# A selective scan with DMA-laid diagonals, and its C products split between TensorE with ScalarE and GpSimd

## What was changed

The multiplication by B becomes, for all 16 states, a product of TensorE with a diagonal, and the diagonals are made by DMA: the B columns are scattered to the diagonals of a zeroed DRAM tensor, four states at a time, and loaded back 128 x 2048 wide. The scaling of the turned data by ScalarE and GpSimd and the diagonals written by ScalarE go. The multiplication by C is done for eleven states by GpSimd; for the other five TensorE turns the states onto token partitions in a side bank, ScalarE scales them from PSUM by the column of C, and TensorE adds them to the sum by a product with the identity. The split of the rows into bf16 parts, with its small products, goes, and the C products of VectorE go. The softplus works in SBUF and not in a PSUM bank. The orders of all engines are written anew (not shown). The zeroing of the DRAM tensor runs once, ahead of the first image. The core of the diff:

```diff
@@ constants of the scan
-POOL_C = (0, 1, 2, 4, 5, 6, 8, 9, 10, 12, 13, 14)
-DVE_C = tuple(n for n in range(NS) if n not in POOL_C)
-DIAGONAL = (2, 6, 10, 14)
-SCALED = tuple(n for n in range(NS) if n not in DIAGONAL)
-POOL_PIECES = {0: (3,), 1: (2, 3), 3: (3,), 4: (2, 3), 5: (3,), 7: (2, 3), 8: (2, 3), 9: (3,), 11: (2, 3), 12: (3,), 13: (2, 3), 15: (2, 3)}
-BY_POOL = tuple((n, j) for n in SCALED for j in range(4) if j in POOL_PIECES.get(n, ()))
-BY_ACT = tuple((n, j) for n in SCALED for j in range(4) if j not in POOL_PIECES.get(n, ()))
-SUMS = ((0, 1, 2, 4, 3, 5, 6, 8, 7, 9, 10, 11, 12, 13, 15, 14),
-        (0, 1, 2, 4, 3, 6, 5, 8, 7, 9, 10, 11, 12, 13, 14, 15),
-        (0, 1, 2, 3, 4, 5, 6, 8, 7, 9, 10, 11, 13, 12, 14, 15))
+ACT_C = (2, 5, 8, 11, 14)
+POOL_C = tuple(n for n in range(NS) if n not in ACT_C)
 BLOCKS = NT * K4
-RC = 4
+RC = 5
 HS = 6
+HR = 4
 N4 = T // 128
+PARTS4 = 4
+GROUPS = NS // PARTS4
+ROWS44 = 2 * NS + DTR
...
@@ in selective_scan
+    def diagonal_rows(b, g):
+
+        return bass.AP(spread.tensor, spread[b % 2, g, 0, 0:1].offset,
+                       [[N4 * 128 * PARTS4 + PARTS4, 128], [128 * PARTS4, N4], [1, PARTS4]])
+
+    aside_no = numbers(ASIDE_USES, 9 + N4 * len(ACT_C))
+
+    def aside(b, what):
+        return m.ps[:, ASIDE + aside_no[b, what] % 2, :]
 
...
@@ VectorE
-            def times_c(b, n):
-                if not exists(b):
-                    return
-                g = NS * b + n
-                dve.wait_ge(at["scanned"], N2 * (g + 1))
-                dve.wait_ge(at["saved"], g + 1)
-                dve.wait_ge(at["c_mm"], nth(b, n, DVE_C) + 1)
-                out = three(hs[:, g % HS, :])
-                each = m.ps[:, CB:CB + 1, :].broadcast_to([128, N2, T])
-                nc.vector.tensor_tensor(out, out, each, ALU.mult).then_inc(at["hc_ready"], 1)
-
             def correct(b, t):
                 if not exists(b):
                     return
-                u = N2 * b + t
-                dve.wait_ge(at["sp_act"], 5 * u + 4)
-                if u:
-                    dve.wait_ge(at["sp_pool"], 3 * u - 1)
-                nc.vector.scalar_tensor_tensor(sp_e, sp_w, 1.0, m.ps[:, AH, :], ALU.subtract,
-                                               ALU.subtract).then_inc(at["sp_dve"], 1)
+                dve.wait_ge(at["sp_act"], 3 * (N2 * b + t) + 2)
+                nc.vector.scalar_tensor_tensor(sp_e, sp_w, 1.0, sp_e, ALU.subtract, ALU.subtract).then_inc(at["sp_less"], 1)
 
             for k in range(1, K4):
                 nc.vector.tensor_tensor(dsk[:, 0, :], dsk[:, 0, :], dsk[:, k, :], ALU.add).then_inc(at["ds_summed"], 1)
...
@@ TensorE
             def turn_back(b, n, t):
                 if not exists(b):
@@ -1600,31 +1587,49 @@
                 v = N2 * (NS * b + n) + t
                 if v >= N2:
                     pe.wait_ge(at["scanned"], v - N2 + 1)
-                if n in DIAGONAL:
-                    no = nth(b, n, DIAGONAL)
-                    pe.wait_ge(at["diag_out"], N4 * (no + 1))
-                    pe.wait_ge(at["turn_out"], (N4 + 1) * (b + 1))
-                    for j in range(N4):
-                        ins = nc.tensor.matmul(bank(b, n, t)[:, j * 128:(j + 1) * 128], turned[b % 2][:, j, t * 128:(t + 1) * 128],
-                                               diagonals[no % 2][:, j, :], start=True, stop=True)
-                    ins.then_inc(at["back_mm"], 1)
-                    return
-                pe.wait_ge(at["scaled_act"], pieces_of(b, n, BY_ACT))
-                if n in POOL_PIECES:
-                    pe.wait_ge(at["scaled_pool"], pieces_of(b, n, BY_POOL))
+                if n == 0 and t == 0:
+                    pe.wait_ge(at["aside_out"], max(taken(b, f"turn{j}") for j in range(N4)))
+                group = GROUPS * b + n // PARTS4
+                if n % PARTS4 == 0 and t == 0:
+                    pe.wait_ge(at[D_IN[group % 2]], 16 * (group // 2 + 1))
                 for j in range(N4):
-                    ins = nc.tensor.transpose(bank(b, n, t)[:, j * 128:(j + 1) * 128],
-                                              scaled[nth(b, n, SCALED) % 2][:, j, t * 128:(t + 1) * 128], m.ident[:, :])
+                    ins = nc.tensor.matmul(bank(t)[:, j * 128:(j + 1) * 128], turned[b % 2][:, j, t * 128:(t + 1) * 128],
+                                           diagonals[group % 2][:, j, :, n % PARTS4], start=True, stop=True)
                 ins.then_inc(at["back_mm"], 1)
 
-            def spread_c(b, n):
-                if not exists(b):
-                    return
-                pe.wait_ge(at["parts_out"], b + 1)
-                if nth(b, n, DVE_C):
-                    pe.wait_ge(at["hc_ready"], nth(b, n, DVE_C))
-                nc.tensor.matmul(m.ps[:, CB, :], m.sel[:, NS + n:NS + n + 1].broadcast_to([P, 128]),
-                                 parts[0:P, b % 2, :], start=True, stop=True).then_inc(at["c_mm"], 1)
+            def lay_aside(b, n, j):
+
+                if not exists(b):
+                    return
+                free_aside(b, f"states{n}.{j}")
+                pe.wait_ge(at["scanned"], N2 * (NS * b + n + 1))
+                for t in range(N2):
+                    ins = nc.tensor.transpose(aside(b, f"states{n}.{j}")[:, t * 128:(t + 1) * 128],
+                                              states(b, n, t)[:, j * 128:(j + 1) * 128], m.ident[:, :])
+                ins.then_inc(at["aside_mm"], 1)
+
+            def add_weighed(b, n, j):
+
+                if not exists(b):
+                    return
+                h = N4 * nth(b, n, ACT_C) + j
+                pe.wait_ge(at["aside_out"], taken(b, f"states{n}.{j}"))
+                for t in range(N2):
+                    ins = nc.tensor.matmul(m.ps[:, t, j * 128:(j + 1) * 128], m.ident[:, :], weighed[:, h % HR, t * 128:(t + 1) * 128],
+                                           start=False, stop=(last_in_bank(n, t) and j == N4 - 1))
+                ins.then_inc(at["weighed_mm"], 1)
+
+            def add_up(b, n, t):
+                if not exists(b):
+                    return
+                if b and n == POOL_C[0]:
+                    pe.wait_ge(at["y_out"], N2 * (b - 1) + t + 1)
+                pe.wait_ge(at["hp_ready"], nth(b, n, POOL_C) + 1)
+                for j in range(N4):
+                    ins = nc.tensor.matmul(m.ps[:, t, j * 128:(j + 1) * 128], states(b, n, t)[:, j * 128:(j + 1) * 128],
+                                           m.ident[:, :], start=(n == POOL_C[0] and j == 0),
+                                           stop=(last_in_bank(n, t) and j == N4 - 1), is_transpose=True)
+                ins.then_inc(at[Y_MM[t]], 1)
 
...
@@ ScalarE
-            def scale(b, n, j):
-                if not exists(b):
-                    return
-                if nth(b, n, SCALED) > 1:
-                    past, slot = slot_of(b, n)
-                    act.wait_ge(at["back_mm"], N2 * (NS * past + SCALED[slot] + 1))
-                if first_of(n, j, BY_ACT):
-                    act.wait_ge(at["turn_out"], (N4 + 1) * b + j + 2)
-                nc.scalar.activation(scaled[nth(b, n, SCALED) % 2][:, j, :], turned[b % 2][:, j, :], ACT.Copy,
-                                     scale=b_cols[:, b % 2, j, n:n + 1]).then_inc(at["scaled_act"], 1)
-
-            def diagonal(b, n, j):
-                if not exists(b):
-                    return
-                no = nth(b, n, DIAGONAL)
-                if no > 1:
-                    past, slot = divmod(no - 2, len(DIAGONAL))
-                    act.wait_ge(at["back_mm"], N2 * (NS * past + DIAGONAL[slot] + 1))
-                if n == DIAGONAL[0] and j == 0:
-                    act.wait_ge(at["turn_out"], (N4 + 1) * b + 1)
-                nc.scalar.activation(diagonals[no % 2][:, j, :], m.ident[:, :], ACT.Copy,
-                                     scale=b_cols[:, b % 2, j, n:n + 1]).then_inc(at["diag_out"], 1)
+            def weigh(b, n, j):
+
+                if not exists(b):
+                    return
+                h = N4 * nth(b, n, ACT_C) + j
+                act.wait_ge(at["aside_mm"], taken(b, f"states{n}.{j}"))
+                if h >= HR:
+                    act.wait_ge(at["weighed_mm"], h - HR + 1)
+                if n == ACT_C[0] and j == 0:
+                    act.wait_ge(at["aside_out"], taken(b, "cols"))
+                nc.scalar.activation(weighed[:, h % HR, :], aside(b, f"states{n}.{j}")[:, 0:D2], ACT.Copy,
+                                     scale=rows_cols[:, b % 2, j, NS + n:NS + n + 1]).then_inc(at["aside_out"], 1)
 
...
@@ ScalarE, ahead of the blocks
-            nc.scalar.preload_act_table_set(LN_EXP)
...
@@ GpSimd
         def _(pool):
-            def scale(b, n, j):
-                if not exists(b):
-                    return
-                if nth(b, n, SCALED) > 1:
-                    past, slot = slot_of(b, n)
-                    pool.wait_ge(at["back_mm"], N2 * (NS * past + SCALED[slot] + 1))
```

(283 more changed lines are left out.)

528 lines of the change are left out of this document (198 added, 330 removed), and 4 rows, old and new, of the table ASIDE_USES.

## What the kernel has to compute

```python
xs = jnp.concatenate([x_hwwh, jnp.flip(x_hwwh, axis=-1)], axis=1)
x_dbl = jnp.einsum('bkdl,kcd->bkcl', xs, x_proj_weight)
dts, Bs, Cs = jnp.split(x_dbl, [R, R + N], axis=2)          # R = 12, N = 16
delta = jax.nn.softplus(einsum('bkrl,kdr->bkdl', dts, dt_projs_weight) + dt_projs_bias[None, :, :, None])
def step(h, inp):
    u_l, d_l, B_l, C_l = inp
    h = jnp.exp(d_l[..., None] * A) * h + d_l[..., None] * B_l[:, :, None, :] * u_l[..., None]
    return (h, jnp.sum(h * C_l[:, :, None, :], axis=-1))
```

## The kernel as it stood

| | us |
|---|---|
| median of three runs | 26,326.8 |
| span of the profiled execution | 26,328.3 (its own time is this span; no separate device time was recorded for it) |
| TensorE matmul busy | 24,250.9 (92%) |
| VectorE busy | 22,430.6 (85%) |
| ScalarE busy | 21,136.1 (80%) |
| GpSimd busy | 20,375.4 (77%) |
| VectorE scans (L1453), 12,288 | 14,606.2 |
| GpSimd C products (L2070), 3,072 | 10,651.0 |
| VectorE C products (L1465), 1,024 | 1,775.1 |

### Its profile

One profiled execution on the slowest core, in us unless ns is written; L12 is line 12 of the kernel. 1 busy time (PEld: TensorE's weight loads), 2 busy tenths in 40 slices (PEclk: granted clock), 3 DMA queues, 4 the chain that ended last, 5 costly groups with the idle time before them and its releaser, 6 DMA issues. The chain is left out here.

```text
span 26328.3 us, 441002 instructions
## 1 busy us (share of the span) xinstructions
PE 24250.9 (92%) x150944; PEld 17914.1 (68%) x150944; DVE 22430.6 (85%) x22384; ACT 21136.1 (80%) x41992; POOL 20375.4 (77%) x13385
## 2 busy tenths in 40 slices
PE   8999989998899988999889998899988999889998
PEld 4688646886468864688646886468864688646886
DVE  6799867998679986799867998679986799867998
ACT  5799757997579975799757997579975799757997
POOL 3699846998369984699836998369983699836998
PEclk9999999999999999999999999999999999999999
DMA  0111101111011110111101111011110111101111
GB/s 9 35 51 50 44 6 36 51 51 44 6 36 51 51 44 6 36 51 51 44 6 36 50 51 44 5 36 51 51 44 5 36 51 51 44 5 36 51 51 44
DMA packets 650166, 986.83 MB, mean 37 GB/s; under 512 B 204448, under 2 KB 221728, under 8 KB 644640
## 3 DMA queue, kind: packets, MB, share of 16 engines
q1 hardware_dynamic: 647904, 957.96, 12.7%
HBM read 890.60 MB, written 67.11 MB: 36 GB/s over the span
## 5 line engine op out<-in xcount | busy, mean ns | idle before, releaser
L1453 DVE TENSOR_TENSOR_SCAN arena<-arena,ps 128x512 f32<-128x512 f32 x12288 | 14606.2, 1258 | 161.7 <-PE ps L1616 123.8
L1853 ACT ACTIVATE arena<-arena 128x512 f32<-128x512 f32 x12288 | 8415.9, 720 | 80.7 <-PE ps L1655 80.5
L2070 POOL TENSOR_TENSOR arena<-arena 128x1536 f32<-128x1536 f32 x2304 | 7985.0, 3478 | 9.0 <-ACT arena L1885 8.6
L1655 PE MATMUL ps<-ident,arena 128*128 128x128 f32 x49152 | 6598.3, 274 | 24.5 <-POOL arena L2070 10.1
L1655 PEld LDWEIGHTS ps<-ident,arena 128*128 128x128 f32 x49152 | 5589.1, 141 | 556.9 <-issue 447.7
L1608 PE MATMUL ps<-arena 128*128 128x128 f32 x24576 | 3187.2, 279 | 362.4 <-DVE arena L1453 362.0
L1608 PEld LDWEIGHTS ps<-arena 128*128 128x128 f32 x24576 | 2926.8, 192 | 668.2 <-DVE arena L1453 470.3
L1616 PE MATMUL ps<-ident,arena 128*128 128x128 f32 x18432 | 2657.8, 275 | 161.4 <-DVE arena L1453 156.1
L1616 PE MATMUL ps<-ident,scaled 128*128 128x128 f32 x18432 | 2620.3, 274 | 78.8 <-DVE arena L1453 77.5
L2070 POOL TENSOR_TENSOR arena<-arena,spare 128x1536 f32<-128x1536 f32 x768 | 2666.0, 3471 | 27.1 <-ACT arena L1885 11.0
L1616 PEld LDWEIGHTS ps<-ident,arena 128*128 128x128 f32 x18432 | 2093.6, 141 | 595.0 <-DVE arena L1453 405.9
(11 more groups left out here) (203 smaller groups left out, 37364.6 us busy)
## 6 DMA issues: line engine op xcount, KB each, us to landing
arena<-rows SPq DMA_DIRECT2D x2304, 256.0 KB, 3.1
spare<-rows SPq DMA_DIRECT2D x768, 256.0 KB, 3.1
arena<-x SPq DMA_DIRECT2D x18, 1536.0 KB, 13.0
x<-arena SPq DMA_DIRECT2D x16, 1536.0 KB, 10.7
arena<-x SPq DMA_DIRECT2D x64, 384.0 KB, 8.4
out<-arena SPq DMA_DIRECT2D x64, 384.0 KB, 3.0
rows<-xd SPq DMA_DIRECT2D x256, 64.0 KB, 1.6
arena<-L_conv_fc_w SPq DMA_DIRECT2D x16, 576.0 KB, 5.3
```

The costliest lines, as they stand in the source:

```text
L1453: nc.vector.tensor_tensor_scan(flip(states(b, n, t)), flip(states(b, n, t)), flip(bank(b, n, t)), carry[:, k, N2 * n + t:N2 * n + t + 1], ...
L1655: ins = nc.tensor.matmul(m.ps[:, t, j * 128:(j + 1) * 128], states(b, n, t)[:, j * 128:(j + 1) * 128], m.ident[:, :], start=(n == SUMS[t][ ...
L1853: nc.scalar.activation(states(b, n, t), delta[:, b % 2, t, :], ACT.Exp, scale=aneg[:, b // NT, t, n:n + 1]).then_inc(at["da_ready"], 1)
L2070: nc.gpsimd.tensor_tensor(out, out, each, ALU.mult).then_inc(at["hp_ready"], 1)
```

## Forecast, written ahead of the run

TensorE alone was to bound the scan: 62.7 us plus 16.5 + 13.4 - 2.2 gives 90.4 us a block against 65.0. 26,327 + 256 x 25.4 = 32,830 us; predicted 32,800 us, between 31,900 and 33,900.

## Measured

New time over old: 1.666, so slower.

The changed kernel takes 43,859.4 us (43,853.9 to 43,862.3, four runs) against 26,328.1 us (26,324.1 to 26,332.0, four runs): 1.666 times as long, 95% interval 1.6637 to 1.6684. It is slower, as forecast, but far above the range: 17,531 us were added and 6,470 had been forecast.

The account below looks back on a forecast made before the run.

Parts of the forecast that it names:

- extra work of TensorE: Scan blocks: TensorE gains 27.7 us a block; the block grows by 25.4 us, in each of 256 blocks.
- TensorE alone would set the pace: Scan stage: TensorE gets more work and limits the block, while VectorE, ScalarE and GpSimd are relieved and wait.
- an fp32 product is two instructions: TensorE in the scan: a diagonal product is two instructions at 0.224 us, not priced like a transpose at 0.109 us.
- TensorE would need 90.4 us a block: Scan block: TensorE's 62.7 us plus 27.7 us of added work, where the block took 65.0 us.
- The strided reading of the diagonals should cost nothing: TensorE's diagonal products in the scan: reading the diagonals at a step adds no time; stated as an inference only.
- the added zeroing at the start: Start-up of the kernel: the added zeroing costs tens of microseconds, once.
- The way to the other side: Scan block: diagonal products at a transpose's rate, TensorE about 61 us, block some 62 us, about 25,600 us; faster: 0.04.
- the 144 new products: Scan block: 144 transposes of scaled data become products on TensorE, 144 x 0.115 = +16.5 us.
- The 60 adding products: Scan block: 60 TensorE products add the weighed states, and 60 of 192 summing transposes give way to 60 others: +13.4 us.
- the bf16 products that went: Scan block: the small bf16 products leave TensorE, about -2.2 us.

## Looking back

### Why the prediction was right in its direction and wrong in its size

The main cause of the outcome: the changed kernel makes TensorE the only limit of the scan, and then halves the rate of its commonest instruction by the step at which it reads the diagonals. Of the 17,531 us added, 11,365 are that step, every fourth fp32 word or 16 bytes: with the same diagonals laid one behind the other, so that neighbouring words are read, the kernel took 32,494 us, and everything was still computed. The remaining 6,166 us are the extra work of TensorE, for which the prediction had counted 6,500.

- That TensorE alone would set the pace, the other three engines waiting: right. In 400 us of scan TensorE was busy 400.0, VectorE 189.6, ScalarE 195.0, GpSimd 149.0. All four had been between 385 and 400 before.
- That an fp32 product is two instructions and costs 0.224 us where a transpose costs 0.109: right for operands of neighbouring words. The count came out as 384 instructions a block for 192 products. With neighbouring words in the diagonals, sixteen instructions again took 1.79 us. With the 60 products a block that add ScalarE's states turned into transposes the kernel fell by 1,805 us, where two instructions against one give 1,750.
- That TensorE would need 90.4 us a block: right with the step taken away, where the block took 89.5 us. It took 133.9 as changed.
- "The strided reading of the diagonals should cost nothing, an inference only": this step failed. The prediction gives no row for it. Read at every fourth word, eight instructions took 1.80 us and not 0.90: +0.114 us for each of 384, 43.7 us a block, 11,200 us in 256 blocks. That one term of the sum was set to zero, and it is larger than all the others together.
- That the added zeroing at the start costs tens of microseconds, once: it cost about 19. TensorE's first matmul starts at 41.07 us and not at 21.62.
- The range, 31,900 to 33,900 us, held the kernel without the step (32,480 us with neighbouring words read from the same tile, 32,494 us with the diagonals laid anew) but left no room for that inference to be wrong. The plain alternative, products that take twice as long, would have given 32,800 + 11,000 = 43,800 us.
- The way to the other side, diagonal products at a transpose's rate and so 61 us of TensorE a block and 25,600 us: the products don't run at that rate, and the 61 us were too low as well. By the prediction's own prices TensorE would need 90.4 - 192 x 0.115 = 68.3 us. With the products against the diagonals made transposes, B left out, the block took 69.3 us and the kernel 27,355 us, still slower than before, with TensorE busy 98% of a 400 us stretch.

The trace of the kernel before could mislead on the strided reading. The projection that feeds its scan (L1548) takes 2.57 us for six instructions both where it reads along the rows (from 1014.48 us) and where it reads a transposed block (from 1534.79 us):

```profile
1014.48 2.74 PE L1548 MATMUL ps<-arena 128*108 128x512 f32 x6
1017.05 0.38 PE L1626 MATMUL ps<-arena,sel 96*128 96x512 bf16 x1
...
1534.79 2.74 PE L1548 MATMUL ps<-arena 128*108 128x512 f32 x6
1537.36 0.38 PE L1626 MATMUL ps<-arena,sel 96*128 96x512 bf16 x1
```

But the transposed block is read in runs of eight neighbouring words with a jump between the runs, so these rows say nothing of words without neighbours.

How the 6,166 us split is in part an estimate, as no run took only the 144 new products away. The kernel with all 192 diagonal products as transposes took 5,139 us less than the one with the diagonals one behind the other; three quarters of that, for the 144 new ones, are some 3,850 us. The 60 adding products cost 1,805 us more than transposes would. The rest, about 510 us, is what 60 more transposes a block (0.109 us each) leave after the bf16 products that went (2.2 us) and the 2.3 us a block in which TensorE used to be idle: 256 x (6.5 - 2.2 - 2.3) = 512 us.

### What to carry to other kernels

Price TensorE by instructions and by the layout of each moving operand: an fp32 product of 128 columns is two instructions and an fp32 transpose one, so exchanging a scaled transpose for a product with a diagonal doubles the matmul cost of that step. Interleaving four fp32 tiles to make DMA pieces of 16 bytes left TensorE one word to read in every 16 bytes and cost 0.114 us an instruction here, while it saved no time in the DMA. Where four engines are almost equally full, moving work from three to the fourth lengthens the kernel by nearly all that the fourth gets: here about 27.7 us of TensorE a block, by its instruction rates, made the block 24.5 us longer, from 65.0 to 89.5, even at full rate.

### What the runs showed of the hardware

The time of one fp32 matmul instruction of 128 columns, from start to start, against the step of its moving operand in SBUF, at full granted clock in a steady scan (0.99 for the last): one word 0.112 us, two words 0.114, four words 0.226, eight words 0.230. It is a cliff between 8 and 16 bytes, not a slope. Only fp32 was tried, and only with diagonals as the moving operand.

In the kernel before, a projection that reads runs of eight words, and writes its PSUM bank at a step of 64 words, kept its pace of 0.43 us for 512 columns. It took 2.57 us for six instructions, as in the blocks where reads and writes are contiguous, so neither slowed it.

ScalarE now loads activation tables inside the blocks of the scan, at L1846 (a logarithm) and at L1870 (exponentials). These are its loads in eight blocks (from 2000 to 3068 us). In its scan the kernel before loads a table once an image, ahead of the blocks, and none inside them. The preload by hand went with the change; that this is the reason wasn't tried:

```profile
L1846 ACT ACT_TABLE_LOAD x24 | 30.8, 1283 | 0.4
L1870 ACT ACT_TABLE_LOAD x24 | 30.8, 1283 | 0.4
```

48 loads of 1,283 ns in eight blocks are 7.7 us of ScalarE a block. They lie in its idle time here, as it is busy 195 of 400 us, but a ScalarE that is busy 396.9 of 400, as in the kernel before, would have no room for them. The Trainium skill's page "ScalarE: Activation LUTs", section "What ACT_TABLE_LOAD costs", gives about 1,283 ns for a load, and this trace agrees.
